# Layer 1 of a four-layer block: selection scores of four heads by matmul and turn, values of four heads in one step, a third score bank filled one step ahead, outputs in one bank

## The diff under test

- The selected branch's scores are no longer one matmul for each head and query half with 32 columns. The step `selected` multiplies each head's 32 keys, as weights, with all 256 queries, so that four heads fill the 128 partitions of the spare bank; ScalarE copies them to `s2T`, and `scores` turns the two halves back into the old layout.
- The two value units of two heads in the second half of the queries are one step of four heads; units are reordered for it, and turned probabilities have four buffers.
- Scores have a third bank (7) and are written one step ahead. The outputs of two groups share bank 0, so a group's first values wait for the evacuation of the last group, which comes at the start of its step.
- Values of a pass are written to bank 0 one after the other, and what stood in bank 7 for the selection stands in the spare bank. The projections beside the units and some side work move by a step or two.

```diff
-                pT = lsb("probT1", [P, 2, 512])
+                PR = 4
+                pT = lsb("probT1", [P, PR, 512])
+                s2T = lsb("s2T", [P, S])
...
-                GU = [(0, 0, 0), (1, 0, 0), (0, 1, 0), (1, 1, 0), (2, 0, 0), (0, 1, 2), (1, 1, 2)]
+                GU = [(0, 0, 0), (1, 0, 0), (0, 1, 0), (0, 1, 2), (1, 1, 0), (1, 1, 2), (2, 0, 0)]
+                VALUED_WITH = [0, 1, 2, 2, 3, 3, 4]
+                NV = max(VALUED_WITH) + 1
+                A_TURNED_KEYS = 4
...
-                BESIDE = [0, 2, 4, 5]
+                BESIDE = [0, 1, 3, 4]
...
-                A_NORM, A_TOKENS, A_UNITS, A_SMALL, A_ROOTS, A_LATENTS, A_GATE, A_PLACES, A_SHARED = 13, 17, 18, 19, 20, 23, 25, 28, NU
+                A_NORM, A_TOKENS, A_UNITS, A_SMALL, A_ROOTS, A_LATENTS, A_GATE, A_PLACES, A_SHARED = 13, 16, 17, 19, 20, 23, 27, 30, NU
...
-                    return bank[7 * (g % 2)][:, 0:S]
+                    return bank[0][:, g % 2 * S:(g % 2 + 1) * S]
+
+                def beside_ps(g):
+                    return SPARE[:, 0:S]
 
...
+                def valued(u):
+
+                    g, n = divmod(u, NG)
+                    return g * NV + VALUED_WITH[n] + 1
+
...
-                    return bank[2 + u % 2]
+                    return bank[(2, 3, 7)[u % 3]]
...
-                        if u >= 2:
-                            act.wait_ge(sem("pv"), u - 1)
-                        act.activation(pT[:, u % 2, 0:n], bank[5 + u % 2][:, 0:n], ACT.Copy).then_inc(sem("probT"), 1)
+                        if u >= PR:
+                            act.wait_ge(sem("pv"), valued(u - PR))
+                        act.activation(pT[:, u % PR, 0:n], bank[5 + u % 2][:, 0:n], ACT.Copy).then_inc(sem("probT"), 1)
...
-                        act.wait_ge(sem("pv"), (g + 1) * NG)
+                        act.wait_ge(sem("pv"), (g + 1) * NV)
...
-                    copy_values(1)
...
                     for i in range(LAST):
+                        if i in EVACUATE_AT:
+                            evacuate(EVACUATE_AT[i])
...
-                        if i in (1, 2):
+                        if i < 3:
...
+                        if i < NU and i % NG == A_TURNED_KEYS:
+                            act.wait_ge(sem("s2_ps"), i // NG + 1)
+                            act.activation(s2T[:], beside_ps(i // NG), ACT.Copy).then_inc(sem("s2T"), 1)
...
-                        if i in EVACUATE_AT:
-                            evacuate(EVACUATE_AT[i])
...
                     def values_in(n):
                         k, t = VALUES[n]
-                        if n >= 2:
-                            pe.wait_ge(sem("values"), n - 1)
+                        if n:
+                            pe.wait_ge(sem("values"), n)
                         src, wt = (ccT[QL:P, :], wdv[QL:P, :]) if k == 0 else (xnT, winv[:])
-                        pe.matmul((SPARE, bank[0])[n % 2][:], src[:, t * P:(t + 1) * P], wt, start=True, stop=True).then_inc(sem("values_ps"), 1)
+                        pe.matmul(bank[0][:], src[:, t * P:(t + 1) * P], wt, start=True, stop=True).then_inc(sem("values_ps"), 1)
...
-                        if u >= 2:
-                            pe.wait_ge(sem("prob"), u - 1)
+                        if u >= 3:
+                            pe.wait_ge(sem("prob"), u - 2)
                         if u % NG == 0 and g:
                             pe.wait_ge(sem("q_added"), 2 * g)
                         if u % NG == 1 and g:
                             pe.wait_ge(sem("k_added"), 2 * g)
                         if k == 2:
-                            if g == 0:
-                                pe.wait_ge(sem("k2T"), 1)
-                            for n in range(T * HG):
-                                tt, h = divmod(n, HG)
-                                mm = pe.matmul(ps[:, n * KEEP:(n + 1) * KEEP], qT[0:QK, s, h, tt * P:(tt + 1) * P], k2T[:, g * HG + h, :], start=True, stop=True)
+                            pe.wait_ge(sem("s2T"), g + 1)
+                            for tt in range(T):
+                                mm = pe.transpose(ps[:, tt * P:(tt + 1) * P], s2T[:, tt * P:(tt + 1) * P], ident[:])
...
+                    def selected(g):
+
+                        if g == 0:
+                            pe.wait_ge(sem("k2T"), 1)
+                            pe.wait_ge(sem("extra"), len(EXTRA))
+                        if g == 2:
+                            pe.wait_ge(sem("uk"), 1)
+                        if g == 3:
+                            pe.wait_ge(sem("latT"), 1)
+                        for h in range(HG):
+                            mm = pe.matmul(beside_ps(g)[h * KEEP:(h + 1) * KEEP, :], k2T[:, g * HG + h, :], qT[0:QK, g % 2, h, :], start=True, stop=True)
+                        mm.then_inc(sem("s2_ps"), 1)
+
...
+                        if t and h == 0:
+                            return
                         pe.wait_ge(sem("probT"), u + 1)
-                        if g >= 2 and u % NG == 0:
-
-                            pe.wait_ge(sem("otT"), g - 1)
+                        if g and u % NG == 0:
+
+                            pe.wait_ge(sem("otT"), g)
                         if u == 0:
                             pe.wait_ge(sem("values"), len(VALUES))
-                        if u == 4:
-                            pe.wait_ge(sem("extra"), len(EXTRA))
                         o, last = out_ps(g), u % NG == NG - 1
                         if k == 2:
-                            mm = pe.matmul(o, v2[:, g].rearrange("p h v -> p (h v)"), pT[:, u % 2, 0:S], start=False, stop=False, skip_group_check=True)
+                            mm = pe.matmul(o, v2[:, g].rearrange("p h v -> p (h v)"), pT[:, u % PR, 0:S], start=False, stop=last, skip_group_check=True)
                         elif t == 0:
                             for n in range(HG):
-                                mm = pe.matmul(o[n * VH:(n + 1) * VH, 0:P], vv[:, k, 0, g * HG + n, :], pT[:, u % 2, n * P:(n + 1) * P],
+                                mm = pe.matmul(o[n * VH:(n + 1) * VH, 0:P], vv[:, k, 0, g * HG + n, :], pT[:, u % PR, n * P:(n + 1) * P],
                                                start=u % NG == 0, stop=False, skip_group_check=True)
                         else:
                             for j in range(T):
-                                for n in range(2):
-                                    hh, b = h + n, n * T + j
-                                    mm = pe.matmul(o[hh * VH:(hh + 1) * VH, P:S], vv[:, k, j, g * HG + hh, :], pT[:, u % 2, b * P:(b + 1) * P],
-                                                   start=False, stop=last and j == T - 1, skip_group_check=True)
+                                for hh in range(HG):
+                                    b = hh % 2 * T + j
+                                    mm = pe.matmul(o[hh * VH:(hh + 1) * VH, P:S], vv[:, k, j, g * HG + hh, :], pT[:, (u - 1 + hh // 2) % PR, b * P:(b + 1) * P],
+                                                   start=False, stop=False, skip_group_check=True)
                         mm.then_inc(sem("pv"), 1)
 
                     scores(0)
                     values_in(0)
-                    values_in(1)
                     extra(0)
                     for i in range(LAST):
-                        if 0 < i < NU:
-                            scores(i)
-                        if i in (1, 2):
+                        if i < NU and i % NG == A_TURNED_KEYS:
+                            selected(i // NG)
+                        if i + 1 < NU:
+                            scores(i + 1)
+                        if i < 3:
                             values_in(i + 1)
                         if 3 <= i < NU + 3:
                             turn(i - 3)
@@ -1873,8 +1900,6 @@
                             g, n = divmod(p, NPC)
                             if p:
                                 pe.wait_ge(sem("turned"), p)
-                            if n == 0 and g >= 2:
-                                pe.wait_ge(sem("otT"), g - 1)
                             if p == (G1 - 1) * NPC + 2:
                                 pe.wait_ge(sem("latT"), 1)
                             project(pe, g + 1, n)
@@ -1884,9 +1909,11 @@
                         if i == A_UNITS:
                             units_pe(pe)
                         if i == A_SMALL:
+                            pe.wait_ge(sem("s2T"), 3)
                             small_pe(pe)
                         if i in F_AT:
                             if F_AT[i] == 0:
+                                pe.wait_ge(sem("s2T"), 2)
                                 pe.wait_ge(sem("inner"), R1)
                             t = F_AT[i]
                             for r in range(R1):
@@ -1898,6 +1925,7 @@
                         if i == A_GATE:
 
                             pe.wait_ge(sem("latT"), 1)
+                            pe.wait_ge(sem("s2T"), 4)
                             gate_pe(pe)
```

(27 more changed lines are left out.)

## The computation

```python
def _attn(q, k, v, causal): ...   # softmax(q k^T) v, masked above the diagonal if causal
ks = (sel @ w_selk).reshape(B, KEEP, N_HEAD, NOPE + ROPE_D).transpose(0, 2, 1, 3)
vs = (sel @ w_selv).reshape(B, KEEP, N_HEAD, V_HEAD).transpose(0, 2, 1, 3)
...
a1 = _attn(q, k1, v1, causal=True)
a2 = _attn(q, ks, vs, causal=False)
a3 = _attn(q, kw, vw, causal=True)
g = gate[:, :, None, None, None]
out = g[:, 0] * a1 + g[:, 1] * a2 + g[:, 2] * a3
out = out.transpose(0, 2, 1, 3).reshape(B, T, N_HEAD * V_HEAD)
return out @ w_proj
```

## The kernel as it stood

| | before |
|---|---|
| median of 3 runs | 2083.4 us (2079.33 to 2092.19) |
| profiled execution | 2084.03 us, span 2082.2 us |
| TensorE matmuls, whole span | 1811.7 us busy, 87% |
| VectorE | 1400.8 us, 67% |
| ScalarE | 809.0 us, 39% |
| GpSimd | 709.0 us, 34% |

### One profiled run, no edit

How to read it: one execution, slowest core, us unless ns; L and a number is a source line. 1 busy time by engine, 2 the same in 40 slices (tenths; PEclk the granted TensorE clock), 3 DMA queues, 4 the chain that set the end, 5 groups by cost and what they waited for, 6 DMA issues and landing times. The chain is left out here.

```text
span 2082.2 us, 35325 instructions
## 1 busy us (share of the span) xinstructions
PE 1811.7 (87%) x12150; PEld 1445.3 (69%) x12150; DVE 1400.8 (67%) x3406; ACT 809.0 (39%) x2405; POOL 709.0 (34%) x919
## 2 busy tenths in 40 slices
PE   5766989898989898989688779898989899989997
PEld 4544767676767676767454458787878787878787
DVE  4545868686767776777566656676767676767676
ACT  1322646463646463646223223333333323333332
POOL 0013545453545453545322323222222222222222
PEclk9867999998999998999898879999999999999999
DMA  5000000000000000000210000000000000000000
GB/s 145 0 0 1 1 0 0 0 0 0 0 0 0 0 0 0 0 0 0 90 60 0 0 1 1 1 0 0 0 0 0 0 0 0 0 0 0 0 0 20
DMA packets 13500, 16.69 MB, mean 8 GB/s; under 512 B 5256, under 2 KB 11408, under 8 KB 13088
## 3 DMA queue, kind: packets, MB, share of 16 engines
q1 hardware_dynamic: 12512, 16.01, 2.4%
q10 hardware_dynamic: 960, 0.33, 0.1%
HBM read 15.29 MB, written 1.05 MB: 8 GB/s over the span
## 5 line engine op out<-in xcount | busy, mean ns | idle before, releaser
L1103 POOL TENSOR_TENSOR kk<-kk,edge 128x128 f32<-128x128 f32 x448 | 213.3, 477 | 630.3 <-PE bank L1209 621.8
L1050 DVE COPY_PREDICATED pT<-level,bank 128x256 f32<-128x256 uint32 x448 | 232.1, 518 | 158.6 <-PE bank L1209 154.2
L1736 ACT ACTIVATE sc<-bank,nmax 128x256 f32<-128x256 f32 (+1 forms) x512 | 209.6, 419 | 290.3 <-DVE nmax L1616 290.3
L1209 PE MATMUL bank<-qp,kk 128*128 128x128 f32 x1792 | 277.6, 283 | 23.3 <-DVE qp L1055 23.3
L1209 PEld LDWEIGHTS bank<-qp,kk 128*128 128x128 f32 x1792 | 244.0, 192 | 66.1 <-DVE qp L1055 46.5
L1534 POOL TENSOR_TENSOR sc<-sc,rr 128x512 f32<-128x512 f32 (+1 forms) x224 | 219.8, 983 | 165.4 <-DVE rr L1527 159.0
L1136 ACT ACTIVATE hm<-bank,b 128x256 f32<-128x256 f32 x256 | 121.1, 473 | 336.4 <-PE bank L1177 335.7
L1055 DVE TENSOR_TENSOR qp<-qp,edge 128x256 f32<-128x256 f32 x448 | 192.4, 429 | 0.0
L1616 DVE TENSOR_REDUCE nmax<-bank 128x2 f32<-128x512 f32 (+1 forms) x192 | 132.7, 691 | 45.5 <-PE bank L1819 39.5
L1177 PE MATMUL bank<-xnT,w 128*128 128x256 f32 x512 | 154.0, 383 | 0.0
L1401 POOL TENSOR_TENSOR k3T<-k3T,tk 64x512 f32<-64x512 f32 x66 | 83.1, 1259 | 182.3 <-DVE tk L1381 182.3
(11 more groups left out here) (340 smaller groups left out, 3719.3 us busy)
## 6 DMA issues: line engine op xcount, KB each, us to landing
w<-in_W SPq DMA_DIRECT2D x2, 2048.0 KB
wqkvg<-in_W_qkvg SPq DMA_DIRECT2D x1, 2048.0 KB
out_x<-x SPq DMA_DIRECT2D x1, 1024.0 KB, 5.1
level<-in_c_level SPq DMA_DIRECT2D x1, 896.0 KB
selk<-in_w_selk SPq DMA_DIRECT2D x1, 768.0 KB, 4.8
wink<-in_w_wink SPq DMA_DIRECT2D x1, 768.0 KB, 6.4
wdq<-in_w_dq SPq DMA_DIRECT2D x1, 576.0 KB, 5.4
up<-in_up2T SPq DMA_DIRECT2D x1, 512.0 KB, 4.0
```

The source lines that it names most:

```text
L1050: dve.copy_predicated(right, level[:, n - 1, :].rearrange("p (c h) -> p c h", h=h), ps[:, 0:S].rearrange("p (c h) -> p c h", h=h))
L1103: pool.tensor_tensor(k, k, two[:, :, 1:2].broadcast_to([P, S // (2 * h), h]), ALU.mult).then_inc(sem("keyed"), 1)
L1209: mm = pe.matmul(ps[:, t * P:(t + 1) * P], kk[:, s, t * P:(t + 1) * P], q, start=True, stop=True)
L1736: ins = act.activation(sc[:, i % RS, h * kn:(h + 1) * kn], ps[:, h * kn:(h + 1) * kn], ACT.Exp, bias=nmax[:, i % RS, h:h + 1], accum_out=r ...
```

## Forecast, written ahead of the run

TensorE was taken to set layer 1's pace. 2083 - 49 (work removed) - 16 (waits removed) + 32 (waits added) = 2050 us, put at 2046 because scores ahead hide part of the added waits; range 2020 to 2072 us.

## On the chip

The kernel now needs 2.9% more time.

The changed kernel takes 2144.03 us (median of 4 runs, 2142.61 to 2148.68) against 2083.82 us: 1.0287 times the time before, 95% interval 1.0267 to 1.0308. It is 60 us slower where 38 us less was forecast.

What follows compares the result with a forecast made beforehand.

Steps and rivals of the forecast that it cites:

- idle time of TensorE: Layer 1, each pass: waits added of 4 us against about 2 us of waits removed by scores one step ahead.
- the wait for the selected values: New selection scores need the spare bank, which ScalarE empties late: 2.5 us of TensorE waiting once a pass.
- the copies of the turned scores: TensorE waits for ScalarE's copy of the turned scores: 0.4 us at each of four copies a pass.
- The work removed: Layer 1 TensorE: shorter selection scores and four-head value steps save 6.1 us a pass, 49 us in eight.
- The estimate for the new selection scores: Eight 256-column records put at 2 x 0.43 = 0.86 us; with two turns, 0.73 us saved four times a pass.
- The four-head values: Two two-head value steps, 2 x 0.63 us, become one, 2 x 0.43 us: 0.40 us saved eight times a pass.
- The step that failed first: Scores one step ahead cut TensorE's waits for turned probabilities by about 2 us a pass, 16 us in all.
- The strongest way to the other side: Spare-bank and group waits, 10.3 us a pass against 6.1 saved, nothing hidden: 2117 us; slower by over 1% had chance 0.05.

## Afterwards

### Why the prediction was wrong

The prediction said 2046 us, range 2020 to 2072; measured are 2144.0 us. The main cause: the turned selection scores, at the place where the change puts them, make TensorE wait, and TensorE then runs more of its matmuls at half clock. In 600 us of layer 1 its idle time rose from 58 to 106 us and its time at half clock from 48 to 108 us. With the old selection scores put back alone the kernel took 2084.1 us instead of 2144.0, though it has some 30 us more of matmuls. With both orders of work mended (selected keys and values finished earlier, scores in their own step) and the turned scores kept, it took 2047.7 us, with 48 us of 600 at half clock, as before. There a pass is 101.8 us long with 14.1 us of idle time, against 105.8 us with 10.2 us before: 8.3 us less work and 3.9 us more idle time. That this comes near the forecast of 2046 us, which was 6.1 us less work and 2 us more idle time, is partly luck.

A pass of layer 1 grew from 105.8 us to 112.5 us, by the timeline's starts of the passes (286.5 to 921.4 us for six passes before, 294.1 to 968.9 us after). 6.7 us in eight passes is 54 of the 60 us. Per pass the parts are:

| part | forecast | measured | how read |
|---|---|---|---|
| TensorE work | -6.1 us | -8.3 us | starts in the timeline: selection scores 1.80 to 0.57 + 0.28 us four times, values 2 x 0.57 to 0.58 us eight times |
| idle time of TensorE | +2 us | +9.7 us | 58 us in 600 at 105.8 us a pass, 106 us at 112.5 us |
| half clock | none | +11.8 us at half clock, costing about 5 us (estimate) | 48 us and 108 us in 600, half of it times the busy share 0.82 |

-8.3 + 9.7 + 5 is 6.4 us against 6.7 measured; the clock is given to 0.01, so the last term is good to about 1 us. Against the forecast, idle time missed by 7.7 us a pass and the clock by about 5, and the work saved was 2.2 us more.

Of the 9.7 us, 3.5 are the wait for the selected values, 2.7 the longer wait for the rotated queries and 2.3 the copies of the turned scores. The rest is small waits that came and went.

- The work removed was forecast rightly in kind and too small in size. The estimate for the new selection scores doubled the time of eight 128-column records, 0.86 us; they take 0.64 us. The four-head values were put at 2 x 0.43 us; sixteen records take 0.64 us. And the old selection scores, put at 1.97 us, held TensorE 1.80 us from start to start. The Trainium skill, TensorE: Matmul & The Clock Gate, Part 3: Packing small matmuls — row/col tiling, says that matmuls in different column strips of the array run at the same time; the trace agrees, with 16 records on four strips in 0.64 us where eight on two strips took 0.63.
- The wait for the selected values was forecast at 2.5 us once a pass and measured at 3.54; the copies of the turned scores at 4 x 0.4 = 1.6 us and measured at 12.1 us in 600, 2.3 a pass. The mechanism was right, the size was off. ScalarE reaches a copy late because it stands behind the exponentials of the step and a copy of turned probabilities: the matmuls that it reads were done at 562.15 us, and it began at 565.48.
- The step that failed first is that scores written one step ahead would take away about 2 us of waiting a pass. TensorE's waits for turned probabilities at the values of the second half did fall, from 20.4 to 13.0 us in 600, about 1.2 us a pass. But scores ahead added more elsewhere. The prediction read the waits of before as if they would stay or shrink, and did not ask what had to fit between two fixed points. From the start of a group's last projection of queries to the first scores of the next group, VectorE rotates and GpSimd adds: that stretch is 4.70 us long before (563.66 to 568.36 us) and 4.70 us long after (563.50 to 568.20 us). Wherever TensorE waited for the queries it is 4.69 to 4.79 us before, and 4.69 to 5.52 after, in every pass. Before, it held the scores of a whole unit, 1.03 us, and 0.79 us of waiting. After, the selection unit stands there, its scores cut to two turns of 0.41 us, and the waits in it are 1.13 and 0.99 us. So what was saved there came back as waiting, and the wait for the queries rose from 12.0 to 25.7 us in 600. With the scores back in their own step alone it fell to 3.5 us and the kernel took 2103.6 us; with the old selection scores alone it fell to 3.8 us.
- The step that was missing is the clock. No term of the sum had it, though the page of before has PEclk below 9 in places, and two passes of before with the same 701 matmul records took 103.86 us at a mean clock of 0.98 and 109.06 us at 0.92. After the change 108 us of 600 ran at half clock instead of 48, and where a record fell into that time it took nearly twice as long (1.91 us against 1.05). The kernel with 43 needless matmuls a pass ahead of the waits took 2101.4 us, with the clock at 0.98: 43 us came back with no dependency changed and no time gained in the waits. The Trainium skill, the same page, A second HAM failure mode: psum-queue depth-cycling, describes a kernel where the engine "micro-idles between MM groups frequently enough that HAM oscillates" (its name for what sets the clock) between the levels, so that throughput falls. Waits of 1 to 3.5 us with half-clock rows behind them fit that here, though one of 1.70 us was followed by full clock.
- The strongest way to the other side was put at 2117 us: the full 4.3 us at the spare bank and 1.5 us at each of four groups, 10.3 us a pass, nothing hidden. Its kind was right and its size near the 9.7 us measured, but in part by luck: the spare bank cost 3.54 us and the copies 2.3 in place of 6, and the longer wait for the queries, 2.7 us, was not in it. The clock was not in it either.

What stays open: the time at half clock does not follow idle time alone. Finishing the selected keys and values earlier cut idle time from 106 to 86 us in 600 and left 132 us at half clock. Packing the values, in the kernel with the old selection scores, cost 16 us (2084.1 against 2067.7), and no run tells whether the packed records or the short gaps beside them do it.

### What to carry to other kernels

Before taking work off the busiest engine or moving it, find the chains through other engines that run beside it, and what is left to cover them: where the chain is as long as the stretch, a saving in it comes back as a wait. An order that was good with long steps may be bad with short ones, so new steps need their order looked at again. And give the granted clock a term of its own wherever a change opens gaps on TensorE.

### What the runs showed of the hardware that was not expected

- Needless matmuls made the kernel 43 us faster (2144.0 to 2101.4 us), by raising the granted clock of 300 to 900 us from 0.91 to 0.98.
- Two small reorderings gave 17 us and 40 us alone and 96 us together. In between lies the clock: 132 and 84 us of 600 at half clock in the two, 48 us with both, while idle time hardly differs (86, 92 and 83 us).
- The same work runs at either level within one execution. Two passes of the kernel before have the same 701 matmul records and 11.2 and 10.1 us of idle time, and one is 5.2 us longer (stretch, length, busy us and records of TensorE, its weight loads, VectorE, ScalarE and GpSimd, mean granted clock as a share of full, DMA):

```profile
286.46:390.32 103.86, 92.70 (x701) 71.71 (x702) 77.61 (x160) 55.07 (x196) 51.57 (x48) 0.98 0.00 0
390.32:499.38 109.06, 98.95 (x701) 76.66 (x701) 77.74 (x160) 55.07 (x196) 51.56 (x48) 0.92 0.00 0
```

The same holds for the starts of two passes of the kernel after, with 138 records and 5.5 and 5.6 us of idle time in each:

```profile
519.10:547.30 28.20, 22.72 (x138) 15.79 (x138) 15.70 (x29) 11.93 (x43) 10.39 (x10) 0.94 0.00 0
630.90:664.20 33.30, 27.66 (x138) 18.87 (x139) 15.71 (x29) 12.00 (x43) 10.42 (x10) 0.80 0.00 0
```

What decides which level such a stretch gets, no run here shows.
